# Row norms of k read from the diagonal of the gram products in a gated delta-rule layer

## The diff under test

The gram product k k^T has the sums of squares of k on its diagonal. VectorE now takes them from there, for each of the two token tiles, by a product with the identity and a sum along the row, clamps them, and makes the reciprocals and factors, all at the start of the next step, just ahead of the systems. Only q of the core's own tile is squared on GpSimd and summed on TensorE; its clamp stays where the common one was. The square roots on GpSimd go to the head of its list of the next step, ahead of the squares, and the values' copy on ScalarE goes to the next step, between the two pairs of taps.

```diff
--- before.py
+++ after.py
@@ -890,17 +890,15 @@
                     pe.wait_ge(s["nv"], 2 * u)
                     if u >= LAST_LAG - SYSTEM_LAG:
                         pe.wait_ge(s["onT"], u - (LAST_LAG - SYSTEM_LAG) + 1)
-                    for i in range(3):
-                        mm = pe.matmul(bank[3][:, 256 + i:257 + i], sq[:, i * P:(i + 1) * P], ones[:, 0:1],
-                                       start=True, stop=True)
-                    mm.then_inc(s["ssq"], 1)
+                    pe.matmul(bank[3][:, 256:257], sq[:, 0:P], ones[:, 0:1], start=True, stop=True)\
+                        .then_inc(s["ssq"], 1)
 
                 def vturn(self, pe):
                     u = self.u
                     pe.wait_ge(s["mix"], 2 * u + 2)
 
                     pe.wait_ge(s["ktok"], u + 1)
-                    pe.wait_ge(s["ssc"], u + 1)
+                    pe.wait_ge(s["ssc"], 2 * u + 1)
                     for t in range(NT):
                         for h in range(2):
                             mm = pe.transpose(bank[3][:, (2 * t + h) * P:(2 * t + h + 1) * P],
@@ -989,19 +987,27 @@
                     dve.scalar_tensor_tensor(vch[u % 2][:, :], th[:, 3 * P:], 1.0, cv[:, 3 * P:],
                                              ALU.add, ALU.mult).then_inc(s["mix"], 1)
 
-                def clamp(self, dve):
+                def clamp_q(self, dve):
                     u = self.u
                     dve.wait_ge(s["ktok"], u + 1)
                     dve.wait_ge(s["ssq"], u + 1)
-                    dve.tensor_scalar(ssc[self.r][:, :], bank[3][:, 256:259], 4e-24, 0.25, ALU.max, ALU.mult)\
+                    dve.tensor_scalar(ssc[self.r][:, 2:3], bank[3][:, 256:257], 4e-24, 0.25, ALU.max, ALU.mult)\
                         .then_inc(s["ssc"], 1)
 
                 def small(self, dve):
 
                     u, r = self.u, self.r
-                    dve.wait_ge(s["ssc"], u + 1)
+                    dve.wait_ge(s["gram"], u + 1)
+                    for t in range(NT):
+                        dve.tensor_tensor_reduce(out=sq[:, (1 + t) * P:(2 + t) * P], in0=bank[2][:, t * 256:t * 256 + P],
+                                                 in1=ident, scale=1.0, scalar=0.0, op0=ALU.mult, op1=ALU.add,
+                                                 accum_out=ssc[r][:, t:t + 1]).then_inc(s["small"], 1)
+                    dve.wait_ge(s["small"], 4 * u + 2)
+                    dve.tensor_scalar(ssc[r][:, 0:NT], ssc[r][:, 0:NT], 4e-24, 0.25, ALU.max, ALU.mult)\
+                        .then_inc(s["ssc"], 1)
+                    dve.wait_ge(s["ssc"], 2 * u + 2)
                     dve.reciprocal(issc[r][:, :], ssc[r][:, 0:NT]).then_inc(s["small"], 1)
-                    dve.wait_ge(s["small"], 2 * u + 1)
+                    dve.wait_ge(s["small"], 4 * u + 3)
                     dve.tensor_tensor(factor[r][:, :, :, :], heads[:, u, GC:GCD + 1, :, :],
                                       issc[r][:, :].unsqueeze(1).unsqueeze(3).to_broadcast([P, 3, NT, 2]),
                                       ALU.mult).then_inc(s["small"], 1)
@@ -1014,7 +1020,7 @@
                 def systems(self, dve):
                     u, r = self.u, self.r
                     dve.wait_ge(s["gram"], u + 1)
-                    dve.wait_ge(s["small"], 2 * u + 2)
+                    dve.wait_ge(s["small"], 4 * u + 4)
 
                     if u >= RING:
 
@@ -1034,11 +1040,12 @@
                     u = self.u
                     pool.wait_ge(s["mix"], 2 * u + 1)
                     pool.wait_ge(s["ssq"], u)
-                    pool.tensor_tensor(sq[:, :], kq[self.r][:, :], kq[self.r][:, :], ALU.mult).then_inc(s["sq"], 1)
+                    q = kq[self.r][:, 2 * P:3 * P]
+                    pool.tensor_tensor(sq[:, 0:P], q, q, ALU.mult).then_inc(s["sq"], 1)
 
                 def powers(self, pool):
                     r = self.r
-                    pool.wait_ge(s["ssc"], self.u + 1)
+                    pool.wait_ge(s["ssc"], 2 * self.u + 2)
                     pool.tensor_tensor(nh[r][:, :], ssc[r][:, 0:2], power[:, 1:2].to_broadcast([P, 2]), ALU.pow)\
                         .then_inc(s["pow"], 1)
 
@@ -1503,6 +1510,7 @@
             def scalar_unit(act, i):
                 f0 = at(Front, i)
                 f1 = at(Front, i - 1)
+                f2 = at(Front, i - 2)
                 m5 = at(Middle, i - 5)
                 m6 = at(Middle, i - 6)
                 b6 = at(Back, i - 6)
@@ -1510,6 +1518,9 @@
                 b8 = at(Back, i - 8)
                 if f0:
                     f0.taps(act, 0)
+                if f2:
+                    f2.vtoken(act)
+                if f0:
                     f0.taps(act, 1)
                 if b7:
                     b7.scale_v(act)
@@ -1527,7 +1538,6 @@
                     m6.keep_inv(act, 6)
                 if f1:
                     f1.decay(act)
-                    f1.vtoken(act)
                 if b6:
                     b6.scale_vs(act)
                     b6.keep_state(act)
@@ -1545,6 +1555,7 @@
                 b7 = at(Back, i - 7)
                 b8 = at(Back, i - 8)
                 if f2:
+                    f2.small(dve)
                     f2.systems(dve)
                 if f1:
                     f1.silu(dve)
@@ -1568,8 +1579,7 @@
                 if f0:
                     f0.conv(dve, 2, 1)
                 if f1:
-                    f1.clamp(dve)
-                    f1.small(dve)
+                    f1.clamp_q(dve)
                 if b7:
                     b7.variance(dve)
                 if f0:
@@ -1580,16 +1590,17 @@
 
             def gpsimd_unit(pool, i):
                 f1 = at(Front, i - 1)
+                f2 = at(Front, i - 2)
                 b7 = at(Back, i - 7)
                 d3 = group_at(i - 3)
                 d4 = group_at(i - 4)
+                if f2:
+                    f2.powers(pool)
                 if f1:
                     f1.square(pool)
                 if d4:
                     d4.invert(pool, 2)
                     d4.invert(pool, 3)
-                if f1:
-                    f1.powers(pool)
                 if b7:
                     b7.root(pool)
                 if f1:
@@ -1710,6 +1721,7 @@
                 back[15].out_proj(pe)
 
             def scalar_last(act):
+                front[15].vtoken(act)
                 back[10].scale_v(act)
                 middle[11].keep_inv(act, 5)
                 middle[13].keep_inv(act, 4)
@@ -1757,6 +1769,7 @@
                 back[15].keep_onT(act)
 
             def vector_last(dve):
+                front[15].small(dve)
                 front[15].systems(dve)
                 back[9].normal(dve)
                 back[10].right_side(dve)
@@ -1808,6 +1821,7 @@
 
             def gpsimd_last(pool):
                 last = Diagonals(NK // GROUP - 1)
+                front[15].powers(pool)
                 back[10].root(pool)
                 last.invert(pool, 0)
                 last.invert(pool, 1)
```

## The program it belongs to

```python
mixed = silu(causal_conv4(x @ W_qkv.T))          # 16 k/q heads of 128, 32 v heads of 128
q, k = l2n(q) * DK ** -0.5, l2n(k)               # l2n(t) = t / max(norm(t), 1e-12)
A = -((k * beta) @ k.T * decay) * strict         # per head and chunk of 64 tokens
Tm = inverse(eye - A)                            # unit lower triangular
u, kcd = Tm @ (v * beta), Tm @ (k * beta * exp(gc))
# per chunk: v_new = u - kcd @ S;  out = (q * exp(g)) @ S + (q @ k.T * decay) @ v_new
# S = S * exp(g_last) + (k * exp(g_last - g)).T @ v_new
y = (rmsnorm(out) * norm_w * silu(x @ W_z.T)) @ W_out.T
...
x = x + 0.5 * ternary_ffn(layernorm(x))
x = x + softmax_attention(layernorm(x))
x = x + 0.5 * ternary_ffn(layernorm(x))
x = x + 0.5 * mxfp4_ffn(layernorm(x))
x = x + linear_attention(layernorm(x))           # the block above, where the change acts
x = x + 0.5 * mxfp4_ffn(layernorm(x))
```

## The kernel as it stood

| | |
|---|---|
| median of 3 | 486.98 us (486.46 to 488.88) |
| profiled execution | 484.19 us, span 482.4 us (cores 478.0 to 482.4) |
| busy share of the span | PE 77%, PE weight load 60%, DVE 63%, ACT 46%, POOL 35% |
| granted TensorE clock, mean | 0.83 on the slowest core, 0.829 to 0.857 over the cores |

### Profiler output for the unedited kernel

The page is one execution under the profiler, slowest core; times in us unless marked ns, Lnnn a source line. Parts: engine busy times, 40 slices in busy tenths (PEclk is TensorE's granted clock), DMA queues, the critical chain, the costliest instruction groups (busy, mean ns, idle before and its releaser), DMA issues. The chain is left out here.

```text
span 482.4 us, 10805 instructions; the slowest of 8 cores (478.0 to 482.4 us)
## 1 busy us (share of the span) xinstructions
PE 372.0 (77%) x4126; PEld 291.7 (60%) x4126; DVE 305.4 (63%) x822; ACT 221.8 (46%) x577; POOL 169.2 (35%) x365
## 2 busy tenths in 40 slices
PE   0285896746674577886999999999999888876955
PEld 0174675534543456674778777887777677654734
DVE  1778899985935458875767778877778432222232
ACT  1530642743141434524566575666666464234323
POOL 3301205001331402483818446383664816030020
PEclk9997756697968588887998999999999785657676
DMA  7884000000000033435241523424321141020000
GB/s 217 264 176 141 0 0 2 2 0 0 1 0 1 1 84 105 115 117 117 92 96 45 137 94 104 123 83 92 122 46 32 45 102 40 0 44 26 0 1 12
DMA packets 47555, 32.32 MB, mean 67 GB/s; under 512 B 28176, under 2 KB 39952, under 8 KB 47504
## 3 DMA queue, kind: packets, MB, share of 16 engines
q1 hardware_dynamic: 46736, 29.07, 22.0%
q0 software_dynamic: 624, 2.23, 2.2%
q10 hardware_dynamic: 144, 0.33, 0.3%
HBM read 26.06 MB, written 5.57 MB: 66 GB/s over the span
## 5 line engine op out<-in xcount | busy, mean ns | idle before, releaser
L979 DVE SCALAR_TENSOR_TENSOR cod<-bank,taps,cod 128x128 f32<-128x128 f32 x192 | 74.1, 441 | 17.5 <-ACT cod L935 16.9
L862 PE MATMUL bank<-xnT,w_mix 128*128 128x256 f32 (+1 forms) x256 | 59.0, 382 | 3.5 <-DVE cod L979 3.5
L862 PEld LDWEIGHTS bank<-xnT,w_mix 128*128 128x128 f32 x256 | 46.9, 209 | 10.2 <-issue 4.2
L935 ACT ACTIVATE cod<-bank,taps 128x128 f32<-128x128 f32 (+1 forms) x64 | 24.9, 445 | 33.9 <-PE bank L862 26.2
L1123 POOL TENSOR_TENSOR tern<-tern,arena 64x14 f32<-64x14 f32 (+6 forms) x112 | 31.4, 280 | 8.8
L1120 POOL TENSOR_TENSOR arena<-tern 64x14 f32<-64x14 f32 (+6 forms) x112 | 30.2, 270 | 8.1
L1025 DVE SCALAR_TENSOR_TENSOR arena<-bank,softmax_space,act_s 128x128 f32<-128x128 f32 x64 | 18.0, 344 | 18.5 <-PE bank L926 18.5
L378 POOL TENSOR_SCALAR rstd<-mv 128x1 f32<-128x1 f32 x11 | 2.4, 220 | 76.5 <-DVE mv L354 76.5
L1439 POOL TENSOR_TENSOR softmax_space<-softmax_space,power 128x2 f32<-128x2 f32 x16 | 11.1, 694 | 49.9 <-DVE softmax_space L1423 33.4
L1277 DVE COPY arena<-bank 32x128 f32<-32x128 f32 (+1 forms) x48 | 16.1, 336 | 18.3 <-PE bank L1213 16.8
L1257 ACT ACTIVATE arena<-bank 32x128 f32<-32x128 f32 (+1 forms) x48 | 14.4, 300 | 28.0 <-PE bank L1235 20.7
(11 more groups left out here) (247 smaller groups left out, 1013.0 us busy)
## 6 DMA issues: line engine op xcount, KB each, us to landing
w_mix<-in_w_mix SPq DMA_DIRECT2D x16, 512.0 KB, 3.6
w_z<-in_w_z SPq DMA_DIRECT2D x16, 256.0 KB, 2.7
systems<-arena SPq DMA_DIRECT2D x16, 256.0 KB, 3.5
w_out<-in_w_out SPq DMA_DIRECT2D x14, 256.0 KB, 3.9
arena<-in_w_up SPq DMA_DIRECT2D x1, 1024.0 KB, 9.7
arena<-in_w_gate SPq DMA_DIRECT2D x1, 1024.0 KB, 12.4
arena<-in_w_down SPq DMA_DIRECT2D x1, 1024.0 KB, 14.8
arena<-in_up POOLq DMA_DIRECT2D x1, 1024.0 KB, 14.4
```

What stands on the lines that cost most here:

```text
L862: mm = pe.matmul(bank[pair][:, j * T + first:(j + 1) * T], w_mix[u % 2][:, k, c * P:(c + 1) * P], xnT[:, k, first:T], start=(k == 0), stop ...
L935: act.activation(cv[:, dst], bank[c // 2][:, src], ACT.Copy, scale=taps[:, u, c, TAPS - 1:TAPS]).then_inc(s["tap"], 1)
L979: dve.scalar_tensor_tensor(cv[:, dst], bank[c // 2][:, src], taps[:, u, c, TAPS - 1 - shift:TAPS - shift], cv[:, dst], ALU.mult, ALU.add). ...
```

## Forecast, written ahead of the run

The prediction took TensorE to set the pace from step 6, VectorE in steps 2-5. Terms minus 6.5, plus 3.5, plus 3, minus 2, about plus 1 us gave minus 1 to minus 5 us: 484.0 us, range 478.0 to 491.0.

## Timing with the edit

The edit cost 1.5% of the run time.

| | before | after |
|---|---|---|
| median | 486.77 us (4 runs, 486.46 to 488.88) | 494.95 us (4 runs, 492.85 to 495.49) |
| ratio, 95% interval | | 1.0154 [1.0117, 1.019] |
| span of the slowest core | 482.4 us | 491.0 us |
| mean granted clock, over the cores | 0.829 to 0.857 | 0.819 to 0.835 |

A forecast was written before the change was run, and what follows sets the result against it.

The forecast's parts named there:

- the price of GpSimd's new order: GpSimd's root ahead of the squares, behind inversions or a waiting spread: 1 to 2 us in each of two or three steps.
- an old wait that was to go: The values' copy's wait of 3.74 us behind GpSimd's inversions would go, worth about 2 us once.
- The strongest way to the other side: Second taps waiting for GpSimd delay q's clamp in every other filled step, values' transposes wait, TensorE gains nothing: 491 us.
- What TensorE saves: From step 6 on, two ones-column products fewer and less waiting: 0.5 to 0.8 us a step, 5 to 8 in ten.
- The reductions on VectorE: Between gram products and systems: about 1.3 us later, mostly idle time in filled steps, 3 to 4 us in steps 2-5.
- later clamps in filled steps: In the filled steps, later clamps were to take back about 1 us of the gain.

## Afterwards

### Why the prediction was wrong

The time was forecast at 484.0 us, 478 to 491, and was 494.95 us. The step that failed is the price of GpSimd's new order: the root ahead of the squares, behind inversions or a waiting spread, was put at 1 to 2 us in each of two or three steps, and cost 11 to 14 us.

- **Main cause: the values' copy on ScalarE waits for a square root that GpSimd takes only after its inversions.** The forecast saw the new order and put about 3 us on it, against 2 us for an old wait that was to go, so 1 us net. The old wait did not go: the copy had waited for the root in 4 of 16 units, 5.6 us in all, and after the change it waited in 12, 18.6 us. With the root left out and a plain multiply on VectorE in its place, so that the copy no longer waits for GpSimd, the changed kernel ran at 0.987 [0.980, 0.994] of the time before instead of 1.015 [1.012, 1.019]. With GpSimd still taking the root at the same place, but nothing waiting for it, it ran at 0.993 [0.990, 0.996], 482.7 us. These differences, 2.2 to 2.85% of 487 us, are the 11 to 14 us. Moving copy and root alone, with all else as before, cost 1.5% [1.0, 2.1], as much as the whole loss.
- **Why the sum had it small.** It counted a few stalled steps, and no stall in the filled steps, where the solves fill TensorE. In the trace the copy waited for the root in all eight of the filled steps between units 6 and 14, 11.5 us in all, against none before; these eight steps are 4.4 us longer with the wait than without it (116.0 against 111.6 us), at a granted clock of 1.00 in both. One filled step shows it: sums clamped at 292.60 us, root at 297.34 behind an inversion, copy at 298.13 after 1.66 us of waiting. In the early steps, units 0 to 6, the wait goes with 5.7 us (77.5 against 71.8).
- **The strongest way to the other side was named with the right queue, but the wrong path.** It ran from the held second pair of convolution taps through the clamp of q's sum to the values' transposes, at 491 us. The trace has no wait of those transposes for the clamp in the filled steps. What held TensorE was the PSUM bank that the copy reads, into which the next sums and the turned outputs go, and ScalarE's in-order list behind the copy. In one early step TensorE's sum of q waited 2.56 us for the copy.
- **What TensorE saves: right in kind and size, but only where nothing waits for the root.** The forecast had 0.5 to 0.8 us a step, about 0.53 for two products left out and 0.2 for the copy's new place. With k's two sums left out of TensorE's work, q's standing in for them and nothing moved, the kernel took 479.9 us against 486.9, ratio 0.982 [0.976, 0.988], and eight filled steps became 3.5 us shorter, 0.44 us a step. In the changed kernel without the wait they are 5.2 us shorter than before, 0.65 us a step. The further 1.7 us go with the copy's new place: before, TensorE's matmuls waited 2.7 us in these steps for ScalarE ahead of the state products, and after the change they do not; no run separates it from the rest. With the wait the changed kernel kept only 0.8 us. The early steps gained 2.5 us from the sums left out, where none was forecast.
- **The reductions on VectorE: right in kind and nearly in size.** They stand 1.21 us ahead of the systems, against 1.3 us forecast. Added alone they cost 0.52% [0.19, 0.85] (489.4 us), of which 2.1 us in the early steps, against 3 to 4 us forecast, and 0.3 us in eight filled steps, where VectorE has idle time.
- The 1 us that the sum took back for later clamps in filled steps has no row behind it, and no run takes it by itself.
- The rival that the reductions are the main cause falls with this: alone they cost 0.5%, and the changed kernel without the wait for the root still contains them and is faster than the kernel before.
- The rival that the held taps are the main cause falls too: with the copy behind both pairs of taps the kernel took 497.2 us, as TensorE then waited for the copy in every filled step, 7.9 us in eight.

The Trainium skill, "Perfetto Trace Analysis", section "Tensor Engine Instruction (MATMUL, LD_WEIGHTS)", says that "ACT/DVE/GPSIMD are strict FIFO". By that rule a root that is ready waits for whatever stands ahead of it, and this trace agrees, with 4.7 us from the clamp's end to the root in the filled step above.

What stays open is the size of the loss in the early steps. In the filled steps the parts measured alone add up: 2.1 us for the moved copy, 0.3 for the reductions and minus 3.5 for the sums left out are minus 1.1, against minus 0.8 measured. In the early steps they come to 3.8 us (4.2, 2.1 and minus 2.5), against 7.0. TensorE's clock goes with the rest: there it was 0.80 to 0.82 on all cores of the changed kernel, and 0.85 to 0.88 before. In one execution of the kernel without the wait, the cores at 0.80 took 75.9 us for these steps and those at 0.86 to 0.88 took 70.8 to 71.9, so I estimate that such a difference of clock is worth about 4 us. Whether the new waits brought the lower clock is not shown, as no run holds the clock fixed.

### What to carry to other kernels

When a small result is moved to another step, look at what stands ahead of its producer in that engine's list at the new time, and not only at how long it takes (0.7 us here). A root whose input was ready 4.7 us earlier was held by an inversion, and everything behind its reader in a second list was held with it. Then list who writes what the reader reads: a late reader of a PSUM bank holds the bank's next writer. A saving on the engine that sets the pace is best priced alone, by leaving the work out and moving nothing, before its cost is judged. Where a stage's clock differs between two kernels, or between the cores of one, compare the cores at the same clock too.

### What the runs showed of the hardware that was not expected

The last of the steps with all stages, unit 14 to 15, took 12.7 us on five cores of the kernel before and 16.95 us on the other three, with the same program. The windows of these stretches, core 1 and then core 2 (columns as in the earlier trace rows):

```profile
371.93:384.59 12.66, 9.85 (x194) 7.59 (x192) 6.64 (x22) 7.73 (x23) 10.63 (x30) 1.00 0.20 53
```

```profile
374.28:391.23 16.95, 15.46 (x261) 12.12 (x258) 6.52 (x23) 8.28 (x24) 11.62 (x31) 0.70 0.23 48
```

The granted clock was 1.00 on the first and 0.70 on the second, that is, at 2.4 GHz throughout or partly at 1.2 GHz; on both it had been 1.00 in the filled steps ahead. The sums of squares with the column of ones took 0.83 us on the first and 1.44 us on the second. (TensorE's counts differ because a batch of 64 small matmuls stands at the window's edge.) The Trainium skill, "TensorE: Matmul & The Clock Gate", section "What's actually happening", names these two levels, and the rows agree. The short step was no gain: from unit 14 to the end of the span the first core took 109.7 us and the second 108.1. So a step there should not be compared by itself.
